# x in three groups, mask in five, ScalarE's small loads held until chunk 1 is masked, zero fill and second biases issued behind the last weight chunk

## The chip, the cores and the metric

The kernel runs on one core of one Trainium2 chip. The metric is the device time of one execution in microseconds (us); of three runs the median counts.

## The reference, cut to what matters

The batch is 64, with 5000 genes, 16 tokens and 128 features. The mask is shared by all 16 tokens.

```python
W = weight * mask[None, :, :]              # (16, 5000, 128) f32, 41 MB
h = jnp.einsum('bg,egp->bep', x, W) + bias # (64, 16, 128)
h = h + attention(layernorm(h))            # gated, causal over the 16 tokens
h = h + ffn(layernorm(h))                  # one of 8 experts per token, w1, b1, w2, b2
```

The attention multiplies by `w_qkv`, `w_a` and `w_out` with biases; the expert layer picks one of eight weight sets for each token.

## The kernel before

The weight streams through a ring of seven slots of 1 MB on the sync engine's queue: two halves (tokens 0 to 7, then 8 to 15) of 20 chunks, and each chunk holds two tiles of 128 genes (chunk 0 of a half is the last full tile with the 8 genes left over and the bias row). VectorE multiplies a chunk in place by the mask, TensorE multiplies it with x and adds into PSUM, and that frees the slot for the chunk seven places on. x (1248 KB) and the mask (39 tiles of 64 KB) come on the same queue among the first chunks. Between its chunks of the first half VectorE also works out constants and splits the output biases into bf16 parts. While the second half streams, the attention of the first half runs, in an order fixed by two tables that say how many chunks VectorE and TensorE take after each stage. Then come the attention of the second half, the routing (rows scattered into a zero-filled DRAM region) and the expert layer, whose weights are loaded into the ring once it is empty.

Of the kernel before, what the change touches and what calls it, by code (L numbers as in the profile page):

```python
# [20 lines left out]
P = 128  # L21
B = 64
# [24 lines left out]
NCH = -(-(GT + 1) // TC)  # L47


MASK_GROUPS = ((0, 2), (2, 10), (10, 18), (18, 26), (26, 38))  # L50
SLOT = EH * TC * D
NSLOT = 7
UB = 16
# [8 lines left out]
REGION_TILES = NX * NU + NU + NX - 1  # L62
ROW = D + 4
ZERO_TILES = (REGION_TILES + 1) // 4
ZERO_AT = (NCH + 3, NCH + 6, NCH + 9, NCH + 12)
NCONST = 15
NO_TOKEN = 4096

# [16 lines left out]
def build(nc, x_t, w_main, w_rest, m_main, m_rest, gamma, w_qkv, bq, bk, b_v, w_a, ba, w_out, b_out,  # L85
          w_s, b_s, w1b1, w2, b2, out):
    ctx = ExitStack()
    with ctx:
# [125 lines left out]

        slot_in = [sem(f"slot_in{i}") for i in range(NSLOT)]
        mask_in = [sem(f"mask_in{i}") for i in range(len(MASK_GROUPS))]
        x_in = sem("x_in")
        ones_in = sem("ones_in")
        small_in = sem("small_in")
        bias_in = sem("bias_in")  # L220
# [79 lines left out]

        def rows_of(c):

            ts = (GT - 1, GT) if c == 0 else range(TC * (c - 1), TC * c)
            return [(t, P if t < GT else KREM) for t in ts]

        def slot_in_count(n):

            total = 0
            for m in range(n % NSLOT, n + 1, NSLOT):
                total += 32 if m % NCH == 0 else 16  # L310
            return total

        def mask_group(c):
            return next(g for g, (t0, t1) in enumerate(MASK_GROUPS) if c == 0 or t0 <= TC * (c - 1) < t1)

        def chunk_view(n):
            return ring[:, n % NSLOT, :].rearrange("p (t e d) -> p t e d", e=EH, t=TC)
# [61 lines left out]
        @block.sync  # L379
        def _(sp):  # L380
            def load_chunk(n):
                half, c = divmod(n, NCH)
                s = slot_in[n % NSLOT]
                if n >= NSLOT:
                    sp.wait_ge(used, n - NSLOT + 1)
                v = chunk_view(n)
                if c == 0:
                    sp.dma_start(v[:, 0, :, :], w_main[half, :, GT - 1, :, :]).then_inc(s, 16)
                    sp.dma_start(v[0:KREM, 1, :, :], w_rest[half]).then_inc(s, 16)
                else:  # L390
                    t0 = TC * (c - 1)
                    sp.dma_start(v, w_main[half, :, t0:t0 + TC, :, :]).then_inc(s, 16)

            def load_mask(g):
                t0, t1 = MASK_GROUPS[g]
                if g == 0:
                    sp.dma_start(maskt[:, GT - 1, :], m_main[:, GT - 1, :]).then_inc(mask_in[0], 16)
                    sp.wait_ge(ones_in, 2)
                    sp.dma_start(maskt[0:GREM, GT, :], m_rest).then_inc(mask_in[0], 16)
                sp.dma_start(maskt[:, t0:t1, :], m_main[:, t0:t1, :]).then_inc(mask_in[g], 16)  # L400

            for n in range(2 * NCH):
                load_chunk(n)
                if n < len(MASK_GROUPS):
                    load_mask(n)
                if n == 0:
                    sp.dma_start(xT[0:GREM, GT, :], x_rest).then_inc(x_in, 16)
                    sp.dma_start(xT[:, 0:GT, :], x_main).then_inc(x_in, 16)
                if n == NCH:
                    sp.dma_start(wa_sb[:], w_a).then_inc(wa_in, 16)  # L410
                if n == NCH + 2:
                    sp.dma_start(wqkv_sb[:, 2 * INNER:3 * INNER], w_qkv[:, 2 * INNER:3 * INNER]).then_inc(wv_in, 16)
                if n == NCH + 1:
                    sp.dma_start(wqkv_sb[:, 0:2 * INNER], w_qkv[:, 0:2 * INNER]).then_inc(wqk_in, 16)
                if n == NCH + 7:
                    sp.dma_start(wout_sb[:], w_out.rearrange("(c p) d -> p c d", p=P)).then_inc(wout_in, 16)
                if n in ZERO_AT:
                    i = ZERO_AT.index(n)
                    sp.wait_ge(const_pool, NCONST)
                    sp.dma_start(sorted_rows[i * ZERO_TILES * P:(i + 1) * ZERO_TILES * P, :]  # L420
                                 .rearrange("(p t) r -> p t r", p=P), zero_rows[:]).then_inc(zeroed, 16)
                if n == NCH + 4:
                    sp.dma_start(b2_bc[:], b2.rearrange("(a e) d -> a (e d)", a=1).broadcast_to([P, NX * D])).then_inc(b2_in, 16)

            sp.wait_ge(used, 2 * NCH)
            sp.dma_start(w1_sb, w1b1).then_inc(w1_in, 16)
            sp.dma_start(w2_sb.rearrange("p (e f) -> p e f", e=NX), w2).then_inc(w2_in, 16)
            sp.wait_ge(place_done, 1)

            def first_row_of(j):  # L430
                return sp.value_load(place_i[0:1, j:j + 1], min_val=0, max_val=REGION_TILES * P)

            known = [first_row_of(j) for j in range(3)]

            sp.wait_ge(spread, 16 * NT)
            sp.wait_ge(ao_ps, 2 * HP)
            for j in range(TILES):
                first_row = known[j] if j < len(known) else first_row_of(j)
                if j >= 4:
                    sp.wait_ge(srow_in[j % 4], 16 * (j // 4))  # L440
                sp.dma_start(srow[:, j, :], sorted_rows[bass.ds(first_row, P), :]).then_inc(srow_in[j % 4], 16)
# [99 lines left out]

        @block.scalar
        def _(act):
            for dst, src in ((gamma_sb[:], gamma), (bq_sb[:], bq), (bk_sb[:], bk), (ba_sb[:], ba), (ws_sb[:], w_s),
                             (bs_bc[:], b_s.broadcast_to([P, NX]))):
                act.dma_start(dst, src).then_inc(small_in, 16)
            act.dma_start(bias_f[:, BV], b_v.broadcast_to([3 * NX, INNER])).then_inc(bias_in, 16)
            act.dma_start(bias_f[:, BO], b_out.broadcast_to([3 * NX, D])).then_inc(bias_in, 16)
            act.preload_act_table_set("natural_log_exp_and_others")
            act.wait_ge(small_in, 16 * 6)  # L550
            act.wait_ge(const_dve, 1)
            count = [0]
# [121 lines left out]
        def _(dve):  # L674
# [9 lines left out]
            def mask_chunk(n):  # L684
                half, c = divmod(n, NCH)
                dve.wait_ge(slot_in[n % NSLOT], slot_in_count(n))
                v = chunk_view(n)
                if half == 0:
                    g = mask_group(c)
                    dve.wait_ge(mask_in[g], 48 if g == 0 else 16)  # L690
                if c == 0:
                    for r, k in enumerate((P, KREM)):
                        t = GT - 1 + r
                        ins = nc.vector.tensor_tensor(v[0:k, r, :, :], v[0:k, r, :, :],  # L694
                                                      maskt[0:k, t:t + 1, :].broadcast_to([k, EH, D]), ALU.mult)
                        if r:
                            ins.then_inc(masked, 1)
                else:
                    t0 = TC * (c - 1)
                    step = 1 if n == 2 * NCH - 1 else TC  # L700
                    for r in range(0, TC, step):
                        m = maskt[:, t0 + r:t0 + r + step, :].rearrange("p t (a d) -> p t a d", a=1)\
                            .broadcast_to([P, step, EH, D])
                        nc.vector.tensor_tensor(v[:, r:r + step], v[:, r:r + step], m, ALU.mult).then_inc(masked, 1)  # L704
# [20 lines left out]
            def constants():  # L725
# [6 lines left out]
                for t in range(NT):  # L732
                    half, u = divmod(t, NU)
                    link(nc.vector.tensor_single_scalar(row_token[:, t, :], tok[:], u * UB * E + half * EH, ALU.add))
                dve.wait_ge(small_in, 16 * 6)
                nc.vector.tensor_scalar_mul(nba_sb[:], ba_sb[:], -1.0).then_inc(const_dve, 1)

# [20 lines left out]
            nc.vector.memset(maskt[0:KREM, GT, :], 1.0).then_inc(ones_in, 1)  # L758
            nc.vector.memset(xT[0:KREM, GT, :], 1.0).then_inc(ones_in, 1)
            for n in range(NCH):  # L760
                if n == 3:
                    constants()
                if 6 <= n < 10:
                    bias_parts(n - 6)
                if n == 11:

                    dve.wait_ge(colmean_ps, 1)
                    nc.vector.tensor_tensor(wc_sb[:], ws_sb[:], bank[3][:, 0:NX], ALU.subtract).then_inc(wc_done, 1)
                mask_chunk(n)
# [269 lines left out]
        def _(pe):  # L1039
            ahead = Ahead(PE_AHEAD)  # L1040

            def multiply_chunk(n):

                half, c = divmod(n, NCH)
                v = chunk_view(n)
                pe.wait_ge(masked, n + 1)
                for i, (t, k) in enumerate(rows_of(c)):
                    if i and n == 2 * NCH - 1:
                        pe.wait_ge(masked, n + 2)
                    for s in range(2):  # L1050
                        mm = nc.tensor.matmul(sums(half)[s * B:(s + 1) * B, :], xT[0:k, t, :],  # L1051
                                              v[0:k, i, s * NU:(s + 1) * NU, :],
                                              start=(t == GT - 1), stop=(t == GT - 2), tile_position=(0, s * B))
                mm.then_inc(used, 1)

            def keep_clock(n):
# [1 line left out]
                for _ in range(n):  # L1058
                    nc.tensor.matmul(bank[7][:], ones_bf[:], restart[:, 0:HTOK], start=True, stop=True)  # L1059

            pe.wait_ge(x_in, 32)
            for n in range(NCH):
                if n == 5:

                    pe.wait_ge(const_pool, NCONST)
                    pe.wait_ge(small_in, 16 * 6)
# [306 lines left out]
```

## Time and profile before

| | |
|---|---|
| time, median of 3 runs (lowest to highest) | 224.26 us (223.83 to 225.04) |
| profiled execution: its time, its span | 224.2 us, 222.5 us |
| granted TensorE clock, mean | 0.965 |
| busy share of the span: TensorE, VectorE, ScalarE, GpSimd | 82%, 78%, 28%, 18% |
| mask multiplications (L704), VectorE busy | 85.6 us in 39 instructions |
| weight matmuls (L1051), TensorE busy | 82.0 us in 320 instructions |
| DMA: bytes, mean rate over the span | 57.29 MB, 257 GB/s |

The span is what the profiler records between the first and the last instruction; the time is what the run took. Stamps in rows are microseconds from the span's start. A row of the timeline is: start, length, engine, line, operation, tiles, shapes, count, and in brackets the idle time before it and what ended it.

### The profile page before, as it was taken

Reading aid. Unit: us, or ns where it says so; the run is one execution under the profiler, and the core shown is the slowest. Engines: PE = TensorE matmul, PEld = TensorE weight load, DVE = VectorE, ACT = ScalarE, POOL = GpSimd, SP = SyncE. Lnnn points to the kernel's source line nnn. Section 1 sums busy time; section 2 is a strip of 40 time slices with the busy share of each in tenths; the row PEclk is TensorE's granted clock in tenths of the full one; section 3 lists DMA queues with packets and bytes.
Section 4 is the critical chain, followed back from the end, with each engine's and each line's share of the span. In section 5 each row is a group of like instructions: output and inputs, shape, how many; then the busy total and the mean of one; then the engine's idle time right before and its main releaser. Section 6 shows DMA issues by size and latency. Waiting matters only on the chain.

```text
span 222.5 us, 3930 instructions
## 1 busy us (share of the span) xinstructions
PE 183.4 (82%) x1465; PEld 90.2 (41%) x1465; DVE 173.0 (78%) x281; ACT 61.5 (28%) x145; POOL 39.4 (18%) x68
## 2 busy tenths in 40 slices
PE   0168468779899999999899898999997697999970
PEld 0011111122222432344333136326786345999960
DVE  0448779999998999999999948695884774788840
ACT  1000000000001429722110003698421303677740
POOL 7920000000001010000000002010007150466651
PEclk9999995999999999999999999999999589999998
DMA  6899999999999999999999708930001013220000
GB/s 173 315 407 422 421 423 423 415 424 420 420 403 409 411 409 405 401 416 371 418 424 421 290 1 289 430 134 6 0 7 36 12 49 77 68 78 26 15 27 0
DMA packets 13007, 57.29 MB, mean 257 GB/s; under 512 B 2656, under 2 KB 5378, under 8 KB 7740
## 3 DMA queue, kind: packets, MB, share of 16 engines
q1 hardware_dynamic: 10964, 54.85, 62.1%
q0 software_dynamic: 1088, 2.12, 2.8%
q8 instruction: 11, 0.18, 0.3%
q10 hardware_dynamic: 936, 0.08, 0.3%
q14 instruction: 8, 0.07, 0.1%
HBM read 52.47 MB, written 5.02 MB: 258 GB/s over the span
## 4 chain that ended last, share of the span: by engine, by line
PE 34%; DVE 33%; DMA 16%; issue 9%; SPq 3%; POOL 2%; ACT 1%; DVEq 0%; POOLq 0%
DVE ring L704 19%; DMA ring<-in_w_main 14%; PE bank L1301 6%; PE bank L1311 6%; PE bank L1051 5%; PE bank L1102 3%; DVE cum L877 2%; PE bank L1234 2%; PE bank L1212 2%; PE bank L1165 2%; PE bank L1181 2%; PE bank L1148 2%; PE bank L1188 2%; DVE att L914 1%; POOL sorted_rows L518 1%
## 5 line engine op out<-in xcount | busy, mean ns | idle before, releaser
L1051 PE MATMUL bank<-ring,xT 128*64 128x512 f32 (+1 forms) x320 | 82.0, 644 | 25.5 <-DVE ring L704 15.3
L704 DVE TENSOR_TENSOR ring<-ring,maskt 128x2048 f32<-128x2048 f32 (+1 forms) x39 | 85.6, 2228 | 9.9 <-DMA ring<-in_w_main 9.8
L1051 PEld LDWEIGHTS bank<-ring,xT 128*64 128x64 f32 (+1 forms) x320 | 20.8, 143 | 79.0 <-DVE ring L704 37.4
L569 ACT ACTIVATE hraw<-bank 128x512 f32<-128x512 f32 x2 | 1.2, 597 | 83.9 <-DVE stats L708 83.9
L525 POOL DMA_DIRECT2D h_rows<-hraw x4 | 2.4, 608 | 114.6 <-ACT hraw L569 114.6
L535 POOL DMA_INDIRECT out_tower<-kraw,ks x15 | 17.0, 1137 | 19.9 <-DVE kraw L1019 11.4
L667 ACT ACTIVATE cum<-bank,att 128x128 f32<-128x128 f32 x60 | 17.2, 369 | 8.1 <-PE bank L1301 8.0
L1301 PE MATMUL bank<-gl,att 128*128 128x128 f32 x120 | 16.1, 277 | 0.7 <-ACT gl L657 0.6
L1301 PEld LDWEIGHTS bank<-gl,att 128*128 128x128 f32 x120 | 14.6, 192 | 1.3 <-ACT gl L657 1.1
L518 POOL DMA_INDIRECT sorted_rows<-rows,slot_i x8 | 7.8, 971 | 28.4 <-DVE slot_i L790 26.6
L1059 PE MATMUL bank<-restart,ones_bf 128*128 128x512 bf16 x42 | 11.9, 437 | 0.0
L997 DVE COPY att<-ring 128x516 f32 x15 | 6.4, 429 | 6.1 <-issue 6.1
L1311 PE MATMUL bank<-cum 128*128 128x128 f32 x80 | 10.7, 276 | 0.0
L1311 PEld LDWEIGHTS bank<-cum 128*128 128x128 f32 x80 | 9.7, 192 | 0.1
L597 ACT ACTIVATE vv_both<-bank 64x512 f32<-64x512 f32 x16 | 9.4, 590 | 0.3
L877 DVE TENSOR_TENSOR_SCAN cum<-restart,gl 128x1024 f32<-128x1024 bf16 x4 | 9.2, 2291 | 0.1
L694 DVE TENSOR_TENSOR ring<-ring,maskt 128x1024 f32<-128x1024 f32 (+1 forms) x4 | 4.8, 1231 | 5.3 <-DMA maskt<-in_m_main 5.3
L1181 PE MATMUL bank<-xnT,wqkv_sb 128*128 128x512 f32 x16 | 8.8, 632 | 0.0
L1212 PEld LDWEIGHTS bank<-qs,ks 64*64 64x64 f32 x384 | 6.6, 134 | 5.2 <-issue 5.2
L1212 PE MATMUL bank<-qs,ks 64*64 64x64 f32 x384 | 7.6, 223 | 0.9 <-DVE att L914 0.9
L1188 PE MATMUL bank<-xnT,wqkv_sb 128*128 128x512 f32 x16 | 8.3, 599 | 0.0
L1148 PE MATMUL bank<-xnT,wa_sb 128*128 128x512 f32 x16 | 7.4, 606 | 0.9 <-ACT xnT L575 0.8
(158 smaller groups left out, 211.4 us busy)
## 6 DMA issues: line engine op xcount, KB each, us to landing
ring<-in_w_main SPq DMA_DIRECT2D x38, 1024.0 KB, 12.5
sorted_rows<-zero_rows SPq DMA_DIRECT2D x4, 726.0 KB, 16.3
ring<-in_w1b SPq DMA_DIRECT2D x1, 2064.0 KB, 8.1
ring<-in_w SPq DMA_DIRECT2D x1, 2048.0 KB, 13.7
maskt<-in_m_main SPq DMA_DIRECT2D x3, 512.0 KB, 13.0
xT<-in_x_t SPq DMA_DIRECT2D x1, 1248.0 KB
ring<-in_w_main SPq DMA_DIRECT2D x2, 512.0 KB
ks<-sorted_rows SPq DMA_DIRECT2D x15, 66.0 KB, 1.8
```

The costliest lines, as they stand in the source:

```text
L535: pool.indirect_dma_start(out=out_rows, out_offset=bass.IndirectOffsetOnAxis(ap=srow_token[:, j, :], axis=0), in_=fin[:, j % 4, :], in_off ...
L667: nc.scalar.activation(hid[:, j % 2, o], bank[2 + j % 2][:, o], ACT.Gelu, bias=w1_now[:, j % 3, F + c:F + c + 1]).then_inc(hid_done, 1)
L704: nc.vector.tensor_tensor(v[:, r:r + step], v[:, r:r + step], m, ALU.mult).then_inc(masked, 1)
L877: nc.vector.tensor_tensor_scan(cs.rearrange("p c t -> p (c t)"), restart[:], gs.rearrange("p c t -> p (c t)"), 1.0, ALU.min, ALU.mult)\
L1051: mm = nc.tensor.matmul(sums(half)[s * B:(s + 1) * B, :], xT[0:k, t, :], v[0:k, i, s * NU:(s + 1) * NU, :], start=(t == GT - 1), stop=(t = ...
L1059: nc.tensor.matmul(bank[7][:], ones_bf[:], restart[:, 0:HTOK], start=True, stop=True)
L1148: nc.tensor.matmul(bank[4 + hp][:], wa_sb[:, hp * P:(hp + 1) * P], xnT[:], start=True, stop=True)\
L1181: nc.tensor.matmul(bank[2], wqkv_sb[:, INNER + hp * P:INNER + (hp + 1) * P], xnT[:], start=True, stop=True).then_inc(k_ps, 1)
L1188: nc.tensor.matmul(query_bank(half, hp), wqkv_sb[:, hp * P:(hp + 1) * P], xnT[:], start=True, stop=True).then_inc(q_ps, 1)
L1212: mm = nc.tensor.matmul(o[c:c + GQ, to], ks[r, key_half, hp, t], qs[r, i % 2, t], start=True, stop=True, tile_position=(odd * DH, c))
L1301: mm = nc.tensor.matmul(bank[2 + j % 2][:, c * P:(c + 1) * P], w1v[:, c, :], sxT[:, j % 4, :], start=True, stop=True)
L1311: mm = nc.tensor.matmul(o, hid[:, j % 2, c * P:(c + 1) * P], w2_now[j % 3][:, c * D:(c + 1) * D], start=(c == 0), stop=(c == FC - 1))
```

## The change

The tiles now come in their own order: chunk 0 holds tile 0 and the rest, chunk c the tiles 2c-1 and 2c. x is loaded in three groups (tiles 0 to 4, 5 to 14, 15 to 38), each with a semaphore that TensorE waits on; the mask in five groups of 3, 4, 8, 12 and 12 tiles, issued behind chunks 0, 1, 3, 6 and 11. ScalarE issues its eight small loads after VectorE has masked chunk 1 (before: as its first instructions). VectorE's constants go from chunk 3 to chunk 5, those that need the small loads to chunk 12, the four bias steps from chunks 6 to 9 to chunks 13 to 16. The four zero fills and the load of `b2` leave the stream of the second half and are issued behind its last chunk.

```diff
-MASK_GROUPS = ((0, 2), (2, 10), (10, 18), (18, 26), (26, 38))
+MASK_GROUPS = ((0, 3), (3, 7), (7, 15), (15, 27), (27, GT))
+MASK_AT = (0, 1, 3, 6, 11)
+X_GROUPS = ((0, 5), (5, 15), (15, GT))
+X_AT = (0, 2, 5)
...
-ZERO_AT = (NCH + 3, NCH + 6, NCH + 9, NCH + 12)
...
-            ts = (GT - 1, GT) if c == 0 else range(TC * (c - 1), TC * c)
+            ts = (0, GT) if c == 0 else range(TC * c - 1, TC * c + 1)
...
             for n in range(2 * NCH):
                 load_chunk(n)
-                if n < len(MASK_GROUPS):
-                    load_mask(n)
+                if n in MASK_AT:
+                    load_mask(MASK_AT.index(n))
                 if n == 0:
-                    sp.dma_start(xT[0:GREM, GT, :], x_rest).then_inc(x_in, 16)
-                    sp.dma_start(xT[:, 0:GT, :], x_main).then_inc(x_in, 16)
+                    load_rest()
+                if n in X_AT:
+                    load_x(X_AT.index(n))
...
-                if n in ZERO_AT:
-                    i = ZERO_AT.index(n)
-                    sp.wait_ge(const_pool, NCONST)
-                    sp.dma_start(sorted_rows[i * ZERO_TILES * P:(i + 1) * ZERO_TILES * P, :]
-                                 .rearrange("(p t) r -> p t r", p=P), zero_rows[:]).then_inc(zeroed, 16)
-                if n == NCH + 4:
-                    sp.dma_start(b2_bc[:], b2.rearrange("(a e) d -> a (e d)", a=1).broadcast_to([P, NX * D])).then_inc(b2_in, 16)
-
+
+            sp.dma_start(b2_bc[:], b2.rearrange("(a e) d -> a (e d)", a=1).broadcast_to([P, NX * D])).then_inc(b2_in, 16)
+            sp.wait_ge(const_pool, NCONST)
+            for i in range(4):
+                sp.dma_start(sorted_rows[i * ZERO_TILES * P:(i + 1) * ZERO_TILES * P, :]
+                             .rearrange("(p t) r -> p t r", p=P), zero_rows[:]).then_inc(zeroed, 16)
             sp.wait_ge(used, 2 * NCH)
...
+            act.preload_act_table_set("natural_log_exp_and_others")
+            act.wait_ge(masked, 2)
             for dst, src in ((gamma_sb[:], gamma), (bq_sb[:], bq), (bk_sb[:], bk), (ba_sb[:], ba), (ws_sb[:], w_s),
...
-            act.preload_act_table_set("natural_log_exp_and_others")
...
             for n in range(NCH):
-                if n == 3:
+                if n == 5:
                     constants()
-                if 6 <= n < 10:
-                    bias_parts(n - 6)
-                if n == 11:
+                if n == 12:
+                    bias_constants()
+                if 13 <= n < 17:
+                    bias_parts(n - 13)
+                if n == 17:
...
                 pe.wait_ge(masked, n + 1)
+                if half == 0:
+                    pe.wait_ge(x_in[x_group(c)], 16 * (1 + (x_group(c) == 0)))
...
-            pe.wait_ge(x_in, 32)
             for n in range(NCH):
-                if n == 5:
+                if n == 14:
```

## Rows read from the trace of the kernel before

**Rows 1.** The page: rate of the DMA in 40 slices of 5.56 us; zero fills.

```profile
GB/s 173 315 407 422 421 423 423 415 424 420 420 403 409 411 409 405 401 416 371 418 424 421 290 1 289 430 134 6 0 7 36 12 49 77 68 78 26 15 27 0
...
sorted_rows<-zero_rows SPq DMA_DIRECT2D x4, 726.0 KB, 16.3
```

**Rows 2.** The timeline of VectorE: masks of chunks 5, 9 to 10, 11 to 19, last three.

```profile
29.26 2.29 DVE L704 TENSOR_TENSOR ring<-ring,maskt 128x2048 f32<-128x2048 f32 x1 [2.08 <-DMA ring<-in_w_main]
...
43.08 4.47 DVE L704 TENSOR_TENSOR ring<-ring,maskt 128x2048 f32<-128x2048 f32 x2
...
47.56 19.89 DVE L704 TENSOR_TENSOR ring<-ring,maskt 128x2048 f32<-128x2048 f32 x9
...
123.44 2.29 DVE L704 TENSOR_TENSOR ring<-ring,maskt 128x2048 f32<-128x2048 f32 x1 [0.19 <-DMA ring<-in_w_main]
125.92 2.29 DVE L704 TENSOR_TENSOR ring<-ring,maskt 128x2048 f32<-128x2048 f32 x1 [0.19 <-DMA ring<-in_w_main]
128.85 2.36 DVE L704 TENSOR_TENSOR ring<-ring,maskt 128x1024 f32<-128x1024 f32 x2 [0.64 <-DMA ring<-in_w_main]
```

More of the change, by code:

```diff
@@ L216, in build @@
         mask_in = [sem(f"mask_in{i}") for i in range(len(MASK_GROUPS))]
-        x_in = sem("x_in")
+        x_in = [sem(f"x_in{i}") for i in range(len(X_GROUPS))]
+        rest_in = sem("rest_in")
         ones_in = sem("ones_in")
@@ L301, in rows_of, with x_group @@
         def rows_of(c):
-            ts = (GT - 1, GT) if c == 0 else range(TC * (c - 1), TC * c)
+            ts = (0, GT) if c == 0 else range(TC * c - 1, TC * c + 1)
             return [(t, P if t < GT else KREM) for t in ts]
         def slot_in_count(n):
[L308 to L311, printed above, removed]
+            return 16 * (n // NSLOT + 1)
         def mask_group(c):
-            return next(g for g, (t0, t1) in enumerate(MASK_GROUPS) if c == 0 or t0 <= TC * (c - 1) < t1)
+            return next(g for g, (t0, t1) in enumerate(MASK_GROUPS) if TC * c < t1)
+        def x_group(c):
+            return next(g for g, (t0, t1) in enumerate(X_GROUPS) if TC * c < t1)
         def chunk_view(n):
@@ L387, in load_chunk @@
                 if c == 0:
-                    sp.dma_start(v[:, 0, :, :], w_main[half, :, GT - 1, :, :]).then_inc(s, 16)
-                    sp.dma_start(v[0:KREM, 1, :, :], w_rest[half]).then_inc(s, 16)
+                    sp.dma_start(v[:, 0, :, :], w_main[half, :, 0, :, :]).then_inc(s, 16)
+                    if half:
+                        sp.dma_start(v[0:KREM, 1, :, :], w_rest[half]).then_inc(rest_in, 16)
                 else:
-                    t0 = TC * (c - 1)
+                    t0 = TC * c - 1
                     sp.dma_start(v, w_main[half, :, t0:t0 + TC, :, :]).then_inc(s, 16)
@@ L395, in load_mask, with load_x, load_rest @@
                 t0, t1 = MASK_GROUPS[g]
[L396 to L399, printed above, removed]
                 sp.dma_start(maskt[:, t0:t1, :], m_main[:, t0:t1, :]).then_inc(mask_in[g], 16)
+            def load_x(g):
+                t0, t1 = X_GROUPS[g]
+                sp.dma_start(xT[:, t0:t1, :], x_main[:, t0:t1, :]).then_inc(x_in[g], 16)
+            def load_rest():
+                sp.dma_start(chunk_view(0)[0:KREM, 1, :, :], w_rest[0]).then_inc(rest_in, 16)
+                sp.wait_ge(ones_in, 2)
+                sp.dma_start(maskt[0:GREM, GT, :], m_rest).then_inc(rest_in, 16)
+                sp.dma_start(xT[0:GREM, GT, :], x_rest).then_inc(x_in[0], 16)
             for n in range(2 * NCH):
                 load_chunk(n)
-                if n < len(MASK_GROUPS):
-                    load_mask(n)
+                if n in MASK_AT:
+                    load_mask(MASK_AT.index(n))
                 if n == 0:
-                    sp.dma_start(xT[0:GREM, GT, :], x_rest).then_inc(x_in, 16)
-                    sp.dma_start(xT[:, 0:GT, :], x_main).then_inc(x_in, 16)
+                    load_rest()
+                if n in X_AT:
+                    load_x(X_AT.index(n))
                 if n == NCH:
@@ L688, in mask_chunk @@
                 if half == 0:
-                    g = mask_group(c)
-                    dve.wait_ge(mask_in[g], 48 if g == 0 else 16)
+                    dve.wait_ge(mask_in[mask_group(c)], 16)
                 if c == 0:
-                    for r, k in enumerate((P, KREM)):
-                        t = GT - 1 + r
+                    for r, (t, k) in enumerate(rows_of(c)):
+                        if r:
+                            dve.wait_ge(rest_in, 32 + 16 * half)
                         ins = nc.vector.tensor_tensor(v[0:k, r, :, :], v[0:k, r, :, :],
@@ L698, in mask_chunk @@
                 else:
-                    t0 = TC * (c - 1)
+                    t0 = TC * c - 1
                     step = 1 if n == 2 * NCH - 1 else TC
@@ L734, in constants, with bias_constants @@
                     link(nc.vector.tensor_single_scalar(row_token[:, t, :], tok[:], u * UB * E + half * EH, ALU.add))
+            def bias_constants():
                 dve.wait_ge(small_in, 16 * 6)
@@ L1052, in multiply_chunk @@
                                               v[0:k, i, s * NU:(s + 1) * NU, :],
-                                              start=(t == GT - 1), stop=(t == GT - 2), tile_position=(0, s * B))
+                                              start=(t == 0), stop=(t == GT - 1), tile_position=(0, s * B))
                 mm.then_inc(used, 1)
```

## Prediction

> Two things run at their limit together: the DMA moves about 420 GB/s from the third slice to the end of the weight stream [rows 1], and VectorE waits for the DMA up to chunk 5 at 29.26 us, then no more until the last three chunks [rows 2]. So a saving in the DMA alone counts only where VectorE waits for it.
>
> End of the stream: the zero fills (4 x 726 KB) and b2 (512 KB) are 3.5 MB, about 8 us at 420 GB/s, that leave the second half [rows 1]. VectorE's waits there are only 0.19 + 0.19 + 0.64 us [rows 2], so about 1.0 us comes back, not 8. Behind the stream the fills meet an idle DMA and nobody waits for them.
>
> Start: x and mask spread out let chunks 1 to 11 land 2 to 6 us earlier, but the bytes up to chunk 12 are the same as before, since the last mask group goes ahead of it. Chunk 5 stood behind about 9.6 MB and landed at 29.2 us; chunk 12 now stands behind about 17.0 MB, so it lands at 29.2 + 7.4 / 0.42, about 46.7 us, and VectorE idles until then. From there it owes 8 masks of 2.21 us (19.89 / 9) and the bias steps, which took 13.82 - 4 x 2.23 = 4.9 us between 29.26 and 43.08 [rows 2]: 46.7 + 17.7 + 4.9 = 69.3 us, against 67.4 us now. Early idle time was filled with nothing, and the bias work moved to where VectorE has little slack: about 1.9 us lost. VectorE is unbroken from there to the last chunks, so the loss goes through.
>
> Sum: 224.26 + 1.9 - 1.0, about 225.2 us. The strongest way to the other side: the small loads and the whole of x were what held the first two slices to 173 and 315 GB/s [rows 1], the stream runs 2 to 3 us ahead, and the time is 222.8 us. I expect 225.2 us, range 222.6 to 226.8; faster by over 0.5% 0.22, within 0.5% 0.40, slower by over 0.5% 0.38.

## The result, and the profile after

| | before | after |
|---|---|---|
| median time of 8 runs each, us (lowest to highest) | 224.16 (223.42 to 225.32) | 225.75 (225.04 to 226.27) |
| ratio after to before, 95% interval | | 1.0071 (1.0051 to 1.0091) |
| span of the profiled execution, us | 222.5 | 223.9 |
| VectorE starts the first chunk of the second half, us | 67.38 | 69.25 |
| statistics of the second half (first step of its layernorm) start, us | 133.52 | 134.77 |

The change costs 1.6 us. The page of the kernel after has these rows where [rows 1] stands for before (rate in 40 slices of 5.6 us; the zero fills, with the median us from issue to landing last).

```profile
GB/s 196 411 381 393 414 391 421 421 421 421 421 394 416 420 424 378 190 332 227 318 274 395 412 424 332 417 189 3 6 4 36 12 48 77 74 70 26 15 30 0
...
sorted_rows<-zero_rows SPq DMA_DIRECT2D x4, 726.0 KB, 13.3
```

The second slice is faster (411 against 315 GB/s), the third slower (381 against 407), and in slices 17 to 21 the DMA has room (190 to 332 GB/s): the fills are gone from there, and the next load waits for a free slot. The timeline of VectorE answers to [rows 2]: chunk 4, chunks 6, 7, 8, 11 and 12, the first bias step, chunks 17 to 19, the first chunk of the second half, the last eight chunks, and the statistics.

```profile
20.34 2.29 DVE L714 TENSOR_TENSOR ring<-ring,maskt 128x2048 f32<-128x2048 f32 x1 [2.67 <-DMA ring<-in_w_main]
...
27.43 2.29 DVE L714 TENSOR_TENSOR ring<-ring,maskt 128x2048 f32<-128x2048 f32 x1 [0.33 <-DMA ring<-in_w_main]
32.23 2.29 DVE L714 TENSOR_TENSOR ring<-ring,maskt 128x2048 f32<-128x2048 f32 x1 [2.51 <-DMA ring<-in_w_main]
34.71 2.29 DVE L714 TENSOR_TENSOR ring<-ring,maskt 128x2048 f32<-128x2048 f32 x1 [0.18 <-DMA ring<-in_w_main]
...
42.18 2.29 DVE L714 TENSOR_TENSOR ring<-ring,maskt 128x2048 f32<-128x2048 f32 x1 [0.19 <-DMA ring<-in_w_main]
...
46.55 2.29 DVE L714 TENSOR_TENSOR ring<-ring,maskt 128x2048 f32<-128x2048 f32 x1 [1.85 <-DMA ring<-in_w_main]
48.76 0.47 DVE L757 CAST gl<-aoT 24x640 bf16<-24x640 f32 x1
...
62.64 6.67 DVE L714 TENSOR_TENSOR ring<-ring,maskt 128x2048 f32<-128x2048 f32 x3
69.25 2.34 DVE L704 TENSOR_TENSOR ring<-ring,maskt 128x1024 f32<-128x1024 f32 x2
...
113.95 17.77 DVE L714 TENSOR_TENSOR ring<-ring,maskt 128x2048 f32<-128x2048 f32 x9
134.77 0.89 DVE L718 BATCH_NORM_STATS2 stats<-bank 128x6 f32<-128x128 f32 x4 [3.04 <-PE bank L1067]
```

Three rows of the kernel before answer to those of the second half: its first chunk, chunks 32 to 36, and the statistics.

```profile
67.38 2.34 DVE L694 TENSOR_TENSOR ring<-ring,maskt 128x1024 f32<-128x1024 f32 x2
...
112.09 11.15 DVE L704 TENSOR_TENSOR ring<-ring,maskt 128x2048 f32<-128x2048 f32 x5
...
133.52 0.89 DVE L708 BATCH_NORM_STATS2 stats<-bank 128x6 f32<-128x128 f32 x4 [2.31 <-PE bank L1051]
```

Read the brackets. Before, VectorE had waited in the first half for the last time at 29.26 us; after, it still waits at 46.55 us, for chunk 12, and only then begins the bias work. From there nothing makes it wait, and it reaches the second half at 69.25 us. The last eight chunks (the last in two halves, so nine instructions) now run without a gap. That the end still gives back little is seen in the chain of waits; first the kernel before, then the kernel after (start, length, engine, tile, line):

```profile
116.31 9.58 DMA ring<-in_w_main
...
125.92 2.30 DVE ring L704
...
128.27 1.94 PE bank L1051 x8
...
130.52 1.09 PE bank L1102 x8
131.61 1.87 PE bank L1051 x8
```

```profile
114.04 15.42 DVE ring L714 x7
...
129.51 1.94 PE bank L1067 x8
...
131.76 1.09 PE bank L1117 x8
132.85 1.89 PE bank L1067 x8
```

Before, a landing led to the last chunks; after, VectorE's own masks do. In both, TensorE takes the last chunk only behind a projection of 1.09 us.

### The profile page after: what moved, and what is told of

The parts are those of the page before. It is cut to its first block, busy times and chain, and to the rows that moved or that the text cites. A ratio compares the mean times of both kernels' runs of the same rounds, so it can differ in the third digit from the quotient of the medians.

```text
span 223.9 us, 3946 instructions
## 1 busy us (share of the span) xinstructions
PE 184.1 (82%) x1462; PEld 91.2 (41%) x1465; DVE 173.1 (77%) x281; ACT 61.4 (27%) x145; POOL 40.3 (18%) x68
## 4 chain that ended last, share of the span: by engine, by line
PE 46%; DVE 26%; DMA 15%; issue 4%; SPq 2%; POOL 2%; ACT 1%; DVEq 0%; POOLq 0%
DVE ring L714 17%; DMA ring<-in_w_main 14%; PE bank L1067 10%; PE bank L1316 6%; PE bank L1326 6%; PE bank L1196 4%; PE bank L1163 3%; PE bank L1203 3%; PE bank L1227 2%; PE bank L1117 2%; PE bank L1249 2%; PE bank L1180 2%; PE bank L1173 2%; POOL sorted_rows L527 1%; DVE att L928 1%
## 5 line engine op out<-in xcount | busy, mean ns | idle before, releaser
L1067 PE MATMUL bank<-ring,xT 128*64 128x512 f32 (+1 forms) x320 | 83.0, 657 | 25.8 <-DVE ring L714 17.7
L1067 PEld LDWEIGHTS bank<-ring,xT 128*64 128x64 f32 (+1 forms) x320 | 21.8, 146 | 79.2 <-DVE ring L714 37.3
L579 ACT ACTIVATE hraw<-bank 128x512 f32<-128x512 f32 x2 | 1.2, 597 | 89.1 <-DVE stats L718 89.1
L1316 PE MATMUL bank<-gl,att 128*128 128x128 f32 x120 | 16.1, 278 | 0.7 <-ACT gl L667 0.6
L1075 PE MATMUL bank<-restart,ones_bf 128*128 128x512 bf16 x39 | 11.3, 449 | 0.4 <-issue 0.4
```

The source lines that it names most:

```text
L1316: mm = nc.tensor.matmul(bank[2 + j % 2][:, c * P:(c + 1) * P], w1v[:, c, :], sxT[:, j % 4, :], start=True, stop=True)
```

## The experiments

Theory: the loss is VectorE's bias work (4.9 us), which now stands behind the late chunk 12. Rivals: the fills behind the stream load the DMA when the end needs it; the small loads in the stream hold the weights back. The kernel before took 224.09 us when run beside the kernels of the first four experiments, and 224.35 us beside those of the last two. The ratios given are not exactly the quotients of these medians.

**The bias steps early again.** In the kernel after:

```diff
-                if 13 <= n < 17:
-                    bias_parts(n - 13)
+                if 8 <= n < 12:
+                    bias_parts(n - 8)
```

> The kernel after, with the four bias steps of VectorE put at chunks 8 to 11 instead of 13 to 16; nothing else moves. Theory: the loss is the bias work (4.9 us) standing behind chunk 12, which the DMA does not land before 46.5 us, while VectorE idles 2.5 us at chunk 7 and 1.85 us at chunk 12. With the work ahead of chunk 12, that chunk starts at about 48.5 us, its successors owe 8 masks of 2.21 us, the first half ends at 66.4 us instead of 69.25, and the time falls by about 2.8 us, to 223.0 us. Rival 1, the zero fills and b2 behind the last chunk load the DMA while the last chunks and the end need it: no change, 225.7 us. Rival 2, the small loads inside the stream hold the weights back: no change, 225.7 us.

Measured: 223.46 us, 0.9962 of before (0.9937 to 0.9987). Its timeline of VectorE shows chunk 7, the first bias step, chunks 12 to 16, and the first chunk of the second half:

```profile
31.77 2.29 DVE L714 TENSOR_TENSOR ring<-ring,maskt 128x2048 f32<-128x2048 f32 x1 [2.35 <-DMA ring<-in_w_main]
33.99 0.47 DVE L757 CAST gl<-aoT 24x640 bf16<-24x640 f32 x1
...
48.03 11.08 DVE L714 TENSOR_TENSOR ring<-ring,maskt 128x2048 f32<-128x2048 f32 x5
...
66.04 2.34 DVE L704 TENSOR_TENSOR ring<-ring,maskt 128x1024 f32<-128x1024 f32 x2
```

VectorE meets chunk 12 at 48.03 us without a wait and ends the first half at 66.04 us, 3.2 us earlier (66.4 was expected). Both rivals expected no change. The time fell by 2.3 us against the kernel after.

**The last mask group behind chunk 13.** In the kernel after:

```diff
-MASK_AT = (0, 1, 3, 6, 11)
+MASK_AT = (0, 1, 3, 6, 13)
```

> The kernel after, with the last mask group (12 tiles, 768 KB) issued behind chunk 13 instead of chunk 11; it is first needed at chunk 14. Theory: the bytes ahead of chunk 12 set when VectorE can start its backlog of eight masks and the bias steps. 0.79 MB less at about 0.42 MB per us lands chunk 12 at 44.7 us instead of 46.55, VectorE's idle time before it goes from 1.85 us to about 0, the first half ends at 67.4 us instead of 69.25, and the time falls by 1.8 us, to 223.9 us. Both rivals (zero fills at the end, small loads in the stream): no change, 225.7 us.

Measured: 224.12 us, 1.0009 of before (0.9983 to 1.0035). Its timeline, chunks 11 and 12 and the first chunk of the second half:

```profile
41.71 2.29 DVE L714 TENSOR_TENSOR ring<-ring,maskt 128x2048 f32<-128x2048 f32 x1 [0.19 <-DMA ring<-in_w_main]
44.20 2.29 DVE L714 TENSOR_TENSOR ring<-ring,maskt 128x2048 f32<-128x2048 f32 x1
...
66.90 2.34 DVE L704 TENSOR_TENSOR ring<-ring,maskt 128x1024 f32<-128x1024 f32 x2
```

Chunk 12 starts 2.35 us earlier and so does the second half. So the loss needs two things together: the bytes ahead of chunk 12 in the queue, and the bias steps behind it. Without either one it is gone.

**The bias work late, alone.** In the kernel before (the constants that need the small loads are split off into `bias_constants`; the other constants and TensorE's step for the column means move too, as in the change):

```diff
-                if n == 3:
+                if n == 5:
                     constants()
-                if 6 <= n < 10:
-                    bias_parts(n - 6)
-                if n == 11:
+                if n == 12:
+                    bias_constants()
+                if 13 <= n < 17:
+                    bias_parts(n - 13)
+                if n == 17:
...
-                if n == 5:
+                if n == 14:
```

> The kernel before, with VectorE's work alone moved as in the change: constants to chunk 5, those from the small loads to chunk 12, the bias steps to chunks 13 to 16, the correction of the router weights to chunk 17. Loads, groups and fills stay as before. Theory: chunk 12 lands at 46.6 us as before, but VectorE now waits for it with the bias work still ahead, so the first half ends at about 69.2 us instead of 67.4; at the end the 0.6 us of waits for the last chunks go away; 224.2 + 1.8 - 0.6 is 225.4 us. Rivals 1 and 2 (fills, small loads): no change, 224.2 us.

Measured: 226.00 us, 1.0075 of before (1.0047 to 1.0102), as much as the whole change. The profiled execution was the longest of its five (228.28 us). Its timeline, chunks 11 to 13, the first of the second half, and the last two:

```profile
43.97 2.29 DVE L704 TENSOR_TENSOR ring<-ring,maskt 128x2048 f32<-128x2048 f32 x1 [0.18 <-DMA ring<-in_w_main]
46.46 2.29 DVE L704 TENSOR_TENSOR ring<-ring,maskt 128x2048 f32<-128x2048 f32 x1
50.42 2.29 DVE L704 TENSOR_TENSOR ring<-ring,maskt 128x2048 f32<-128x2048 f32 x1 [0.44 <-DMA ring<-in_w_main]
...
69.56 2.34 DVE L694 TENSOR_TENSOR ring<-ring,maskt 128x1024 f32<-128x1024 f32 x2
...
128.85 4.66 DVE L704 TENSOR_TENSOR ring<-ring,maskt 128x2048 f32<-128x2048 f32 x3 [1.28 <-DMA ring<-in_w_main]
```

With the old loads and the old fills the second half starts 2.2 us late. VectorE met chunk 12 without idle time, having waited some 0.2 us for each of chunks 7 to 11. That the waits for the last chunks would vanish was wrong: one of 1.28 us stood in this longest execution.

**The fills back in the stream.** In the kernel after:

```diff
+                if n in ZERO_AT:
+                    i = ZERO_AT.index(n)
...
+                if n == NCH + 4:
+                    sp.dma_start(b2_bc[:], b2.rearrange("(a e) d -> a (e d)", a=1).broadcast_to([P, NX * D])).then_inc(b2_in, 16)
...
-            sp.dma_start(b2_bc[:], b2.rearrange("(a e) d -> a (e d)", a=1).broadcast_to([P, NX * D])).then_inc(b2_in, 16)
-            sp.wait_ge(const_pool, NCONST)
-            for i in range(4):
...
```

> The kernel after, with the zero fills and the load of b2 put back into the stream of the second half, where they were before. Theory: VectorE reaches the last chunks 1.9 us later than before, by which time they have landed even behind the fills, so the time stays at 225.7 us, at most 0.5 us more. Rival 1 (the fills behind the last chunk cost the time): it falls to 224.2 us. Rival 3 (the fills' move is worth the 0.6 to 1.0 us that the waits at the end lost): it rises to 226.5 us.

Measured: 226.63 us, 1.0124 of before (1.0094 to 1.0154): about 0.9 us more than the kernel after, so the theory's own number for this run was wrong, rival 3's 226.5 us was right, and the fills behind the stream help. The chain of waits says why:

```profile
118.05 9.54 DMA ring<-in_w_main
...
127.61 2.30 DVE ring L718
```

Before, chunk 38 was issued at 116.31 us and landed 9.58 us later; here it is issued 1.74 us later and lands 9.54 us later. Its issue waits for TensorE to free a slot, which comes after VectorE's mask, so with VectorE late the issue and the landing were late too, and a wait (0.15 us for this chunk) stays.

**The fills behind the stream, alone.** In the kernel before, the opposite edit:

```diff
-                if n in ZERO_AT:
-                    i = ZERO_AT.index(n)
...
+            for i in range(4):
+                sp.dma_start(sorted_rows[i * ZERO_TILES * P:(i + 1) * ZERO_TILES * P, :]
...
```

> The kernel before, with only the four zero fills and the load of b2 issued behind the stream's last chunk; loads, groups and VectorE's order stay. Theory: the first half ends at 67.4 us as before, the waits of 0.19, 0.19 and 0.64 us for the last chunks vanish, but TensorE takes the last chunk only behind a projection of 1.1 us, so 0.6 to 0.9 us of the 1.0 us are gained: 224.1 - 0.75, about 223.4 us. Rival (the fills' move costs what it gives, by loading the DMA at the end): 224.1 us or more.

Measured: 223.88 us beside 224.35, 0.9989 (0.9961 to 1.0016): a small gain at most, not told apart from none in time. Its timeline shows no gap in the last chunks and the statistics at 132.96 us, 0.56 us earlier than before:

```profile
112.15 17.76 DVE L701 TENSOR_TENSOR ring<-ring,maskt 128x2048 f32<-128x2048 f32 x9
132.96 0.89 DVE L705 BATCH_NORM_STATS2 stats<-bank 128x6 f32<-128x128 f32 x4 [3.04 <-PE bank L1048]
```

**The loads alone.** The kernel after with the bias steps at chunks 8 to 11 and the fills back in the stream (both edits above):

> The kernel after, with the bias steps at chunks 8 to 11 and the zero fills and b2 back in the stream: what is left of the change is the new groups of x and mask and the held small loads. Theory: VectorE ends the first half about 1.3 us earlier than before (68.3 against 69.6 us for the start of the statistics), and the last chunks still come 9.5 us behind the slot that they wait for, with waits of 0.4 to 1.0 us; 224.1 - 1.3 is 222.8 us if that wait travels with VectorE, and 224.1 us if the bytes alone set the last landing. Rival (the regrouped loads cost time): 224.7 us or more.

Measured: 224.38 us beside 224.35, 1.0000 (0.9977 to 1.0022). In its timeline the second half starts early, and part of the gain is waited away again (chunks 23 and 37); the chain of waits has the landing of chunk 38:

```profile
66.36 2.34 DVE L708 TENSOR_TENSOR ring<-ring,maskt 128x1024 f32<-128x1024 f32 x2
...
76.86 2.29 DVE L718 TENSOR_TENSOR ring<-ring,maskt 128x2048 f32<-128x2048 f32 x1 [0.51 <-DMA ring<-in_w_main]
...
122.97 2.29 DVE L718 TENSOR_TENSOR ring<-ring,maskt 128x2048 f32<-128x2048 f32 x1 [0.19 <-DMA ring<-in_w_main]
...
133.06 0.89 DVE L722 BATCH_NORM_STATS2 stats<-bank 128x6 f32<-128x128 f32 x4 [2.84 <-PE bank L1071]
```

```profile
115.86 9.57 DMA ring<-in_w_main
```

It starts the second half 1.0 us earlier than before and the statistics 0.46 us earlier; in the time that does not show. Of the two times expected, that came out in which the bytes alone set the last landing (224.1 us): chunk 38 landed at 125.43 us, beside 125.89 before, though VectorE was a microsecond ahead.

## Why the prediction was right, and one term too large

The measured loss of 0.7% (225.75 against 224.16 us) is caused by moving VectorE's bias work, four steps of 4.9 us in all, behind weight chunk 12, which lands no earlier than before: VectorE starts the second half 1.87 us later (69.25 against 67.38 us). That move in the old kernel with its old loads and fills, with VectorE's small constants moved as in the change, took 226.00 us, 1.0075 of before, against 1.0071 for the whole change; and the changed kernel with nothing but the bias steps put ahead of chunk 12 again, at chunks 8 to 11, took 223.46 us, faster than before.

- **The bytes decide when chunk 12 lands: right.** The prediction said that splitting x and mask lets chunks 1 to 11 come earlier, but chunk 12 stands behind as many bytes as before and lands at about 46.7 us (its own terms, 29.2 + 7.4 / 0.42, give 46.8). It was masked from 46.55 us on, after 1.85 us of idle VectorE. Chunks 1 to 5 began 4.4 to 6.7 us earlier than before (chunk 1 at 8.95 instead of 13.60 us), and nothing filled the time won. With the last mask group moved behind chunk 13, which takes 768 KB from ahead of chunk 12, chunk 12 began at 44.20 us and the kernel took 224.12 us.
- **The backlog behind it: right.** Eight masks of 2.21 us and 4.9 us of bias steps were to end the first half at 69.3 us instead of 67.4; measured, 69.25 us. A chunk comes about every 2.48 us (masks began at 32.23 and 34.71 us) and takes 2.21 us to mask, so VectorE wins back only some 0.3 us a chunk: work that is put late in the stream is not absorbed. The lateness went through as predicted: 1.86 us still at the last eight chunks (113.95 against 112.09 us). The Trainium skill, "VectorE: DVE Perf Modes", section "The perf-mode tier table (the rule you actually need)", gives f32 `tensor_tensor` on 2048 elements 2293 ns and no faster mode; the traces agree, 2.29 us for one mask.
- **The end: the mechanism was right, the size too large by the traces.** The change takes the zero fills and `b2` out of the stream of the second half. The prediction gave that 1.0 us, the sum of VectorE's waits of 0.19, 0.19 and 0.64 us for the last three chunks. From 1.86 us late at the last eight chunks VectorE came to 1.25 us late at the statistics of the second half (134.77 against 133.52 us): 0.6 us came back. All of it lies ahead of the last chunk: the seven masks from chunk 32 to chunk 38 took 16.1 us before and 15.5 us after. The wait of 0.64 us was not on the path: TensorE took a projection of 1.09 us between the last two chunks, up to 131.61 us, and VectorE had masked the last one by 131.21 us. In time the size is less certain. The fills' move alone brought the statistics forward by 0.56 us, and the time by too little to measure (0.9989, 0.9961 to 1.0016); undone in the changed kernel it cost 0.9 us (226.63 against 225.75 us), of which 0.45 us show at the statistics. Undone in the changed kernel with early bias steps it delayed the statistics by 1.29 us (133.06 against 131.77 us): by these traces the move is worth more where VectorE comes early.
- **The sum.** Predicted were +1.9 and -1.0; measured at the statistics were +1.86 and -0.61, together 1.25 us. From the statistics to the end it is 89.0 us before and 89.1 after, so the span grew by 1.4 us and hardly anything waits for the fills behind the stream; the rest, up to the 1.6 us by which the median time grew, no trace shows. So the loss came out as 1.6 us instead of 0.9: inside the range, but over the half per cent that the case held likeliest (0.40, beside 0.38 for a larger loss) stayed under.
- **The other side, a start-up at a higher rate: not seen.** The strongest rival said that the small loads and the whole of x had held the first two 5.6 us slices to 173 and 315 GB/s, that the stream would run 2 to 3 us ahead without them, and that the kernel would take 222.8 us. The slices did rise, to 196 and 411 GB/s, but ScalarE's small loads, issued from 11.3 to 14.9 us, now met the stream: 353 GB/s between 15.4 and 20.3 us, beside 407 to 424 in the 10 us ahead of that. That the small loads did it was not tried by itself. That the stream was not ahead at chunk 12 is measured: with the old loads and VectorE's work late, chunk 12 was masked from 46.46 us on, with the new loads from 46.55 us on.

The new loads with early bias steps and the fills in the stream took 224.38 us beside 224.35 (0.9977 to 1.0022): by themselves they bring nothing that shows. With the fills out of the stream as well, the same kernel took 223.46 us beside 224.09 (0.9937 to 0.9987). What stays open: the late bias work costs 0.5% more with the new loads and old fills (1.0124) than with the old loads and fills (1.0075); the two intervals overlap.

## What to carry to other kernels

Bringing first data earlier pays only if something useful stands ready to fill the time: put an engine's side work where the engine waits for the stream, and not behind a landing that comes no earlier than before. For a stream whose engine is a tenth faster than its loads (2.21 us of work for a load every 2.48 us), add up the bytes ahead of the last wait and the engine's work behind it; that sum gave the end of the first half within 0.1 us here, and within 0.5 us in three variants. In the trace, a DMA saving at the end was worth the waits on the chain there (0.6 us), and not all waits of the engine that is fed (1.0 us).

## What the runs showed that was not expected

With fills in the stream, VectorE waited for the last chunks whether it came early or late. The chains of waits have chunk 38, issue and time to landing, in the kernel before, in the changed kernel with the fills put back, in the same with early bias steps, and in the old kernel with VectorE's work late:

```profile
116.31 9.58 DMA ring<-in_w_main
...
118.05 9.54 DMA ring<-in_w_main
...
115.86 9.57 DMA ring<-in_w_main
...
118.50 10.33 DMA ring<-in_w_main
```

A late VectorE was expected to find the chunks landed. Instead TensorE freed the slot late, the load was issued late, and it took as long as before or longer. Between 95 and 120 us the DMA moved 372 and 373 GB/s in the two kernels with a late VectorE, against 408 before; why the rate fell was not looked into. An early VectorE did not bring the landing forward as much either: at 420 GB/s, the highest rate of the four, 1.0 us won at the start of the second half became 0.46 us at the landing of chunk 38.
